# Registers for the experts of small tiles, an earlier last u product and earlier gathers in a graph and mixture-of-experts kernel

## The chip, the cores and the metric

The kernel runs on one NeuronCore of a Trainium2 chip. Five engines work side by side and wait for each other by semaphores: TensorE (PE; its weight loads are shown as PEld), VectorE (DVE), ScalarE (ACT), GpSimd (POOL) and SyncE (SP), which issues transfers. The metric is the time of one execution on the device in microseconds.

## The reference

Two layers, each added to its input. `x` is 4096 rows of 256 numbers, `adj` a 4096 x 4096 matrix, mostly zero.

```python
def gnn(cur, inc_m):                       # cur = layernorm(x)
    head = (inc_m > 0).astype(inc_m.dtype)
    head = head / max(sqrt(sum(head * head, axis=-1)), 1e-12)
    inc = inc_m + head
    return (inc @ cur) / sum(inc, axis=-1)

def ffn(x):                                # x = layernorm(x + gnn(...))
    probs = softmax(x @ router_w.T)        # 8 experts
    weights, chosen = top_k(probs, 2)
    weights = weights / (sum(weights) + 1e-9)
    h = relu(einsum('lc,efc->lef', x, w1) + b1)      # 256 -> 1024
    out = einsum('lef,ecf->lec', h, w2) + b2         # 1024 -> 256
    return sum(out[chosen] * weights)
```

## The kernel before, in words

**Precision.** Each float32 operand is split into a high and a low float16 part, and a product is three matmuls (high by high, low by high, high by low).

**Adjacency stage.** 32 row tiles `t` of 128 rows, each in two halves `h`. ScalarE makes a mask (`positive`, `make_mask`) and the high part; VectorE makes the low part (`make_low`), counts the mask's ones (`counts`), turns the counts into a row scale (`head_scale`), scales the mask by it (`add_mask`) and adds the high part (`add_high`): that sum is u. PE takes for each row tile a mask pass, a high pass, a low pass, and the u pass of the row tile before (`period`, `u_pass`); the u pass of row tile 31 stands alone behind the loop. `residual` divides and adds x, `variances` and `norm_rows` normalise a pair of row tiles, `rows_high` and `rows_low` split it for a table of rows in DRAM. PE turns the pair (`turn`) and multiplies by the router (`router`), VectorE chooses two experts per row (`less_max`, `first_choice`, `second_choice`), PE ranks the rows within each expert (`ranks`), VectorE turns ranks into places (`list_places`), and GpSimd scatters row number and gate into a table in DRAM (`scatter`), a quad of four row tiles at a time. Beside it SyncE brings the experts' weights in 32 chunks into `stage`; `weight_high` and `weight_low` split them; `chunks_of(t)` says which chunks are due at row tile t. Chunks of the experts 2 to 7 go back to DRAM (`store_split`) and are loaded (`load_expert`) where the adjacency lay, once it is used up.

**Expert stage.** 40 tiles j = 2m + b: 31 of 256 rows, then 9 of 128 rows ("singles"). The first 6 (`EARLY`) are filled from the first 6 quads alone, before the last two are routed. For a tile, SyncE loads its list from the table (`load_list`), VectorE copies the row numbers (`tokens`), GpSimd gathers the rows (`gather`), PE transposes them (`x_turn`), ScalarE copies them out of PSUM (`x_parts`), PE does the first products (`hidden`, 48 matmuls), ScalarE bias and ReLU, VectorE the split (`h_parts`), PE the second products (`second`, 48 or 24 matmuls), VectorE bias and gate (`outputs`), and GpSimd adds the rows to the output (`put`). PE's order is `hidden(j)`, `x_turn(j + 1)`, `second(j - 1)`. Lists and tiles from j = 6 on are known after the last quad's scatter, for which SyncE waits (L480).

**What sets the order.** Every engine's list is written out by hand and is worked off in order; the middle of the expert stage is a loop on each engine. An expert's number is a value in SBUF: PE, ScalarE and VectorE load it into a register at the start of `hidden` (L731, L1372), `second` (L1413) and `outputs`, and address weights by it. `hidden` also waits for the weights of that expert (L1373, L1374), up to a number that it works out from the register; `wait` with such a number is recorded as L318. The split rows of a tile lie in one of four buffers (`row_buffer`): tiles 0 to 3 have one each, later ones take turns in two. Tiles 0 to 5 share one PSUM bank for the second products, so `second(j)` waits there until `outputs(j - 1)` has read it:

```python
                early = isinstance(j, int) and j < EARLY
                bank = early_yp if early else yp[b]
                wait(pe, y_ready, j if early else j - 1)
```

A list can be copied once it has landed:

```python
                wait(dve, listed_in[b], 16 * (m + 1))
```

Of the kernel before, what the change touches and what calls it, by code (L numbers as in the profile page):

```python
# [20 lines left out]
P = 128  # L21
# [53 lines left out]
def moe_gnn_kernel(nc, x, adj_u, w_all, b1_t, b2_r, rw_t, out):  # L75


    with ExitStack() as ctx:
# [54 lines left out]
        xg = [a[:, b, :].rearrange("p (s d) -> p s d", s=SUB) for a in (stage_h, stage_l) for b in range(2)]  # L133
        y_out = [stage[:, b, 0:SUB * D].rearrange("p (s d) -> p s d", s=SUB) for b in range(2)]
# [202 lines left out]
        def row_buffer(m, b):  # L337

            j = 2 * m + b
            return j if isinstance(j, int) and j < 4 else b  # L340
# [5 lines left out]
        def gathered(j):  # L346

            m, b = (j // 2, j % 2) if isinstance(j, int) else (None, None)
            if m is None:
                return None  # L350
            if j < 4:
                return 16 * SUB
            pairs = (PAIRS - b + 1) // 2 - 1
            return 16 * (SUB * min(m, pairs) + max(0, m - pairs))
# [6 lines left out]

        def chunks_of(t):

            return [t] if t < 4 else [4, 5] if t == 4 else [t + 1] if t < NT - 1 else []
# [5 lines left out]
        def _(sp):  # L370
# [76 lines left out]
            for t in range(NT):  # L447
                for h in range(2):
                    if t < NT - 2:
                        sp.wait_ge(low_ready, 2 * t + h + 1)  # L450
                        load_unit(2 * t + h + 4)
                if t % 2 and t >= 3:
                    p = (t - 3) // 2
                    store_rows(p)
                    if p + 2 < NPAIR:
                        sp.wait_ge(rows_out, 32 * (p + 1))
                        load_x(p + 2)
                for c in chunks_of(t):
# [5 lines left out]
                if t == NT - 2:  # L464
                    sp.wait_ge(tiles_ready, 2)
                    sp.wait_ge(table_put, 16 * (8 * EQ + 1))
                    for j in range(EARLY):
                        load_list(j // 2, j % 2)
# [24 lines left out]
        def _(pool):  # L493
# [43 lines left out]
            def gather(m, b):  # L537
# [44 lines left out]
            step(3)  # L582
# [10 lines left out]
        def _(act):  # L593
# [147 lines left out]
            def x_parts(m, b):  # L741
                j = 2 * m + b
                wait(act, xt_ready, j + 1)
                wait(act, h1_ready, 4 * (j - 1))
                n = 2 * DC * rows_of(j)
                act.activation(xs[b][:, 0:n], (early_xT if isinstance(j, int) and j < EARLY else xT[b])[:, 0:n],
# [6 lines left out]
            x_parts(0, 0)  # L753
            var_root(NPAIR - 1)
# [3 lines left out]
            x_parts(0, 1)  # L758
# [24 lines left out]
        def _(dve):  # L783
# [305 lines left out]
            def tokens(m, b):  # L1089
# [8 lines left out]
                wait(dve, xg_in[k], 0 if isinstance(j, int) and j < 4 else 16 * SUB * (m - 1))  # L1098
# [62 lines left out]
            for t in range(NT):  # L1161
# [5 lines left out]
                if t == NT - 1:  # L1167
                    for j in range(4):
                        tokens(j // 2, j % 2)
# [23 lines left out]
                if t == NT - 3:  # L1193
                    early_tiles()
            residual(NT - 1)
# [35 lines left out]
        def _(pe):  # L1231
# [131 lines left out]
            u_pass(NQ - 1, 3)  # L1363

# [4 lines left out]
            def hidden(m, b, between=None):  # L1369
                j = 2 * m + b  # L1370
                n = rows_of(j)
                e = pe.value_load(tile_expert[0:1, bass.ds(j, 1)], min_val=0, max_val=E - 1)  # L1372
                wait(pe, w_in[0], W_LOADED * (e // 2) + W_LOADED)  # L1373
                wait(pe, w_in[1], W_LOADED * ((e + 1) // 2) + W_LOADED)  # L1374
                wait(pe, xs_ready, j + 1)
                for q in range(4):
# [5 lines left out]
                    for f in range(2 * q, 2 * q + 2):  # L1382
                        o = h1[q][:, (f % 2) * n:(f % 2 + 1) * n]
                        for c in range(DC):
                            x_high, x_low = (xs[b][:, (h * DC + c) * n:(h * DC + c + 1) * n]
# [7 lines left out]
            def x_turn(m, b):  # L1393
# [3 lines left out]
                wait(pe, xg_in[k], gathered(j) if isinstance(j, int) else 16 * SUB * m)  # L1397
# [11 lines left out]
            def second(m, b):  # L1409
# [3 lines left out]
                e = pe.value_load(tile_expert[0:1, bass.ds(j, 1)], min_val=0, max_val=E - 1)  # L1413
# [13 lines left out]
                ins.then_inc(yp_ready, 1)  # L1427

# [24 lines left out]
            with pe.Fori(3, PAIR_LAST) as m:  # L1453
# [35 lines left out]
```

## Time and profile before

| | us |
|---|---|
| median of 3 runs | 954.92 |
| lowest, highest | 953.99, 955.45 |
| the profiled execution | 953.83 |
| its span, first to last instruction | 951.6 |
| PE, PEld busy | 887.0, 782.8 |
| DVE, ACT, POOL busy | 725.6, 618.4, 293.6 |
| mean granted clock of PE | 0.991 |

The span is what the profile shows; some 2 us lie around it. A row of a timeline has the start, the time and the engine of an instruction, its line in the kernel, the tensors it writes and reads and a count; in brackets stands how long its engine had stood idle and what ended that. "issue" is time for which the profile shows no cause. An engine name with q is the engine's sequencer, which works on registers, waits and addresses.

### The profile page before, as it was taken

The page shows a single profiled execution, that of the slowest core. Times are in us where ns is not written, and L with a number is a line of the kernel's source. Part 1 is how long each engine was busy: PE and PEld are TensorE (multiplying, and loading weights), DVE is VectorE, ACT ScalarE, POOL GpSimd, SP SyncE. Part 2 cuts the span into 40 slices and gives each one's busy share as a digit, 9 for nine tenths or more (in the row PEclk, how much of TensorE's full clock was granted, in tenths as well). Part 3 has the DMA queues.
Part 4 walks back from the last instruction along what each step waited for, and adds up shares of the span by engine and source line. Part 5 has one row for each costly group of instructions (what it writes and reads, how often), then busy time and mean ns, then how long its engine had stood idle before and what let it go on. Part 6 is the DMA issues. An engine that isn't in the chain of part 4 may idle for free.

```text
span 951.6 us, 24513 instructions
## 1 busy us (share of the span) xinstructions
PE 887.0 (93%) x8304; PEld 782.8 (82%) x8305; DVE 725.6 (76%) x1571; ACT 618.4 (65%) x843; POOL 293.6 (31%) x225
## 2 busy tenths in 40 slices
PE   0689999999999999999997899999999999999985
PEld 0378888888888888888885788898888898888764
DVE  5889999999999999999997675765555555555443
ACT  4899999999999999999981433344333443334331
POOL 1000000404004050040504563555544555544421
PEclk9899999999999999999998999999999999999999
DMA  9636567786787868878655963332322233322211
GB/s 337 252 111 217 197 229 224 191 288 196 219 308 180 298 193 268 275 179 284 183 162 206 280 199 41 58 50 44 55 50 44 44 47 52 55 39 38 43 30 23
DMA packets 62264, 147.25 MB, mean 155 GB/s; under 512 B 13792, under 2 KB 39776, under 8 KB 52352
## 3 DMA queue, kind: packets, MB, share of 16 engines
q1 hardware_dynamic: 46448, 127.53, 42.2%
q0 software_dynamic: 15760, 19.02, 12.4%
q8 instruction: 30, 0.49, 0.2%
q14 instruction: 26, 0.21, 0.1%
HBM read 115.33 MB, written 31.19 MB: 154 GB/s over the span
## 4 chain that ended last, share of the span: by engine, by line
PE 75%; DVE 12%; issue 4%; ACT 4%; DMA 3%; POOL 1%; SPq 1%; POOLq 0%; ACTq 0%; DVEq 0%
PE PS L1280 10%; PE PS L1250 9%; PE PS L1262 9%; PE PS L1269 9%; PE PS L1388 6%; PE PS L1424 6%; PE PS L1426 6%; PE PS L1425 6%; PE PS L1390 6%; PE PS L1389 5%; DVE W L841 2%; DVE W L861 1%; PE PS L1405 1%; DVE W L867 1%; DMA W<-adj_u 1%
## 5 line engine op out<-in xcount | busy, mean ns | idle before, releaser
L736 ACT ACTIVATE R<-PS,b 128x256 f32<-128x256 f32 (+1 forms) x320 | 126.5, 446 | 251.0 <-PE PS L1390 244.6
L562 POOL DMA_INDIRECT out<-stage,dest x71 | 124.4, 1752 | 177.8 <-DVE stage L1139 93.0
L527 POOL DMA_INDIRECT table<-entry,slots x64 | 91.0, 1422 | 270.3 <-DVE slots L965 253.2
L1388 PE MATMUL PS<-R,W 128*128 128x256 f16 (+1 forms) x640 | 167.0, 262 | 6.3 <-issue 5.1
L1390 PE MATMUL PS<-R,W 128*128 128x256 f16 (+1 forms) x640 | 167.0, 262 | 0.0
L1389 PE MATMUL PS<-R,W 128*128 128x256 f16 (+1 forms) x640 | 166.0, 261 | 0.0
L1424 PE MATMUL PS<-W,R 128*128 x568 | 155.0, 273 | 5.8 <-DVE R L1111 5.0
L1426 PE MATMUL PS<-W,R 128*128 x568 | 154.9, 273 | 0.0
L1425 PE MATMUL PS<-W,R 128*128 x568 | 154.9, 273 | 0.0
L841 DVE SCALAR_TENSOR_TENSOR W<-W 128x2048 f16<-128x2048 f32 x64 | 145.7, 2283 | 4.5 <-ACT W L629 4.2
L618 ACT ACTIVATE W<-W 128x2048 bf16<-128x2048 f32 x64 | 121.7, 1902 | 13.2 <-DMA W<-adj_u 13.2
L1250 PE MATMUL PS<-R,W 128*128 128x257 f16 x1024 | 119.9, 275 | 9.7 <-ACT R L605 6.5
L1280 PE MATMUL PS<-R,W 128*128 128x256 f16 x1024 | 118.6, 275 | 6.3 <-DVE W L867 6.3
L622 ACT ACTIVATE W<-W 128x2048 f16<-128x2048 bf16 x64 | 121.8, 1903 | 0.1
L1262 PE MATMUL PS<-R,W 128*128 128x257 f16 x1024 | 120.5, 274 | 0.0
L1269 PE MATMUL PS<-R,W 128*128 128x257 f16 x1024 | 120.4, 273 | 0.0
L1250 PEld LDWEIGHTS PS<-R,W 128*128 128x128 f16 x1024 | 100.6, 98 | 24.0 <-ACT R L605 6.8
L629 ACT ACTIVATE W<-W 128x2048 f16<-128x2048 f32 x64 | 118.6, 1903 | 0.0
L1280 PEld LDWEIGHTS PS<-R,W 128*128 128x128 f16 x1024 | 100.3, 98 | 19.0 <-DVE W L867 6.5
L1269 PEld LDWEIGHTS PS<-R,W 128*128 128x128 f16 x1024 | 100.2, 99 | 12.2
L1262 PEld LDWEIGHTS PS<-R,W 128*128 128x128 f16 x1024 | 99.1, 98 | 12.3
L1111 DVE TENSOR_TENSOR R<-R 128x512 f16<-128x512 f32 (+1 forms) x160 | 101.5, 634 | 5.5
(199 smaller groups left out, 1225.1 us busy)
## 6 DMA issues: line engine op xcount, KB each, us to landing
W<-adj_u SPq DMA_DIRECT2D x64, 1024.0 KB, 7.9
stage<-w_all SPq DMA_DIRECT2D x32, 512.0 KB, 5.1
W<-w_split SPq DMA_DIRECT2D x12, 1024.0 KB, 12.6
w_split<-stage_h SPq DMA_DIRECT2D x24, 256.0 KB, 3.2
w_split<-stage_l SPq DMA_DIRECT2D x24, 256.0 KB, 3.4
W<-x SPq DMA_DIRECT2D x4, 1024.0 KB, 11.0
x1t<-x SPq DMA_DIRECT2D x16, 256.0 KB, 2.9
xn_rows<-xnt_hl SPq DMA_DIRECT2D x16, 256.0 KB
```

Source lines behind the costliest of these rows:

```text
L736: ins = act.activation(h32[:, f * n:(f + 1) * n], h1[q][:, (f % 2) * n:(f % 2 + 1) * n], ACT.Relu, scale=H_UP / (W_UP * CUR_UP), bias=b1[: ...
L841: dve.scalar_tensor_tensor(low[t % 2][h], adj_sb[:, n % 4, :], ADJ_UP, high[t % 2][h], ALU.mult, ALU.subtract).then_inc(low_ready, 1)
L1250: ins = pe.matmul(o, mu[r][h][:, jj * P:(jj + 1) * P], ch[:, jt, 0:D + 1], start=(jt == 0), stop=(jt == NT - 1))
L1262: pe.matmul(o, high[r % 2][h][:, jj * P:(jj + 1) * P], ch[:, jt, 0:D + 1], start=(jt == 0), stop=False)
L1269: ins = pe.matmul(o, low[r % 2][h][:, jj * P:(jj + 1) * P], ch[:, h * UJ + jj, 0:D + 1], start=False, stop=False)
L1280: ins = pe.matmul(o, mu[r][h][:, jj * P:(jj + 1) * P], cl[:, jt, :], start=False, stop=(jt == NT - 1))
L1388: pe.matmul(o, w1h, x_high, start=(c == 0), stop=False)
L1389: pe.matmul(o, w1h, x_low, start=False, stop=False)
L1390: ins = pe.matmul(o, w1l, x_high, start=False, stop=(c == DC - 1))
L1424: pe.matmul(o, hh[b][:, fs], w2h, start=(f == 0), stop=False)
L1425: pe.matmul(o, hl[b][:, fs], w2h, start=False, stop=False)
L1426: ins = pe.matmul(o, hh[b][:, fs], w2l, start=False, stop=(f == FC - 1))
```

## The change

In words:

- `chunks_of`: from row tile 8 on the weight chunks are due one row tile earlier (two at row tile 8, none at 30).
- SyncE issues the lists of the first six tiles ahead of the chunks of row tile 30.
- VectorE: at row tile 31 the row numbers of four tiles are copied ahead of the low parts; `residual(30)`, `rows_low(14)` and `second_choice(6)` come behind u. The copies for the tiles 6 and 7 come together, ahead of `outputs(1, 0)`.
- PE: tile 0's transposes lie between the halves of the last u pass, tile 1's behind it; `ranks(6)` lie in the middle of tile 0's first products.
- The x parts of the tiles 0 and 1 lie in `stage`, not where the u pass still reads; ScalarE makes both ahead of tile 0's ReLUs.
- Tiles 0 to 7 use four row buffers in turn; GpSimd gathers for 6 and 7 ahead of the puts of 2 and 3. That pair of tiles leaves PE's loop.
- For the 128-row tiles PE loads an expert once, in the middle of an earlier second product, and keeps it for both products; the waits for weights are constants ahead of them.

```diff
+        first_xs = [stage[:, 1, (1 - b) * CH // 2:(2 - b) * CH // 2].bitcast(F16) for b in range(2)]
...
-            return j if isinstance(j, int) and j < 4 else b
+            return j % 4 if isinstance(j, int) and j < 8 else b
...
-            return [t] if t < 4 else [4, 5] if t == 4 else [t + 1] if t < NT - 1 else []
+            return [t] if t < 4 else [t + 1] if 4 < t < 8 else [t + 2] if 8 < t < NT - 2 else {4: [4, 5], 8: [9, 10]}.get(t, [])
...
+                if t == NT - 2:
+                    sp.wait_ge(tiles_ready, 2)
+                    sp.wait_ge(table_put, 16 * (8 * EQ + 1))
+                    for j in range(EARLY):
+                        load_list(j // 2, j % 2)
                 for c in chunks_of(t):
...
-                elif isinstance(j, int) and j < 6:
+                elif isinstance(j, int) and j < 8:
                     waits_apart(pool, (tok_ready, j + 1), (xt_ready, j - 3))
...
-            step(3)
+            gather(3, 0)
+            gather(3, 1)
+            put(1, 0)
+            put(1, 1)
...
             x_parts(0, 0)
+            x_parts(0, 1)
             var_root(NPAIR - 1)
             hidden(0, 0)
             rows_high(NPAIR - 1)
             copy_turned(NPAIR - 1)
-            x_parts(0, 1)
...
+            for j in range(4):
+                tokens(j // 2, j % 2)
+            make_low(NT - 1, 0)
+            counts(NT - 1)
+            make_low(NT - 1, 1)
+            head_scale(NT - 1)
+            for h in range(2):
+                add_mask(NT - 1, h)
+            for h in range(2):
+                add_high(NT - 1, h)
+            residual(NT - 2)
+            rows_low(NPAIR - 2)
+            second_choice(NQ - 2)
             residual(NT - 1)
...
             h_parts(1, 1)
+            tokens(3, 0)
+            tokens(3, 1)
             outputs(1, 0)
             h_parts(2, 0)
             outputs(1, 1)
-            tokens(3, 0)
             h_parts(2, 1)
             outputs(2, 0)
-            tokens(3, 1)
             single_tiles()
...
-            def u_pass(q, r):
+            def u_pass(q, r, between=None):
                 t, o = 4 * q + r, acc[r % 2][:, 0:D]
                 for h in range(2):
+                    if h == 1 and between:
+                        between()
...
-                e = pe.value_load(tile_expert[0:1, bass.ds(j, 1)], min_val=0, max_val=E - 1)
-                wait(pe, w_in[0], W_LOADED * (e // 2) + W_LOADED)
-                wait(pe, w_in[1], W_LOADED * ((e + 1) // 2) + W_LOADED)
+                if n == P:
+                    e = expert
+                else:
+                    e = load_expert_of(j)
+                    wait(pe, w_in[0], W_LOADED * (e // 2) + W_LOADED)
+                    wait(pe, w_in[1], W_LOADED * ((e + 1) // 2) + W_LOADED)
...
+                        if s == 0 and f == FC // 2 and next_single:
+                            following = load_expert_of(next_single)
...
+            u_pass(NQ - 1, 3, between=lambda: x_turn(0, 0))
+            x_turn(0, 1)
             pe.wait_ge(tiles_ready, 2)
-            x_turn(0, 0)
-            ranks(NQ - 2)
-            hidden(0, 0)
+            hidden(0, 0, between=lambda: ranks(NQ - 2))
             turn(NPAIR - 1)
-            x_turn(0, 1)
...
-            for j in range(2 * PAIR_LAST, TILES):
-                step(j // 2, j % 2, more=j + 1 < TILES)
-            second(LAST, 1)
+            for b in range(2):
+                pe.wait_ge(w_in[b], W_LOADED * E // 2)
+            hidden(PAIR_LAST, 0)
+            x_turn(PAIR_LAST, 1)
+            expert = {PAIRS: second(PAIR_LAST - 1, 1, next_single=PAIRS)}
+            for j in range(PAIRS, TILES):
+                hidden(j // 2, j % 2, expert=expert[j])
+                following = j + 1 if j + 1 < TILES else None
+                if following:
+                    x_turn(following // 2, following % 2)
+                expert[j + 1] = second((j - 1) // 2, (j - 1) % 2, expert=expert.get(j - 1), next_single=following)
+            second(LAST, 1, expert=expert[TILES - 1])
```

## Rows read from the trace of the kernel before

**Rows 1.** The page: busy time and share by engine; the group of the low parts.

```profile
PE 887.0 (93%) x8304; PEld 782.8 (82%) x8305; DVE 725.6 (76%) x1571; ACT 618.4 (65%) x843; POOL 293.6 (31%) x225
...
L841 DVE SCALAR_TENSOR_TENSOR W<-W 128x2048 f16<-128x2048 f32 x64 | 145.7, 2283 | 4.5 <-ACT W L629 4.2
```

**Rows 2.** PE's waits from 500 us on: us in total, times, longest.

```profile
PE PS L1280 <- DVE W L867: 6.3, 1, 6.3
PE PS L1388 <- issue: 5.1, 8, 2.2
PE PS L1424 <- DVE R L1111: 5.0, 9, 0.7
...
PE PS L1388 <- ACT R L746: 1.2, 1, 1.2
...
PE PS L1288 <- ACT diag L641: 0.5, 1, 0.5
```

**Rows 3.** Stretches: us; busy PE, PEld, DVE, ACT, POOL; clock; DMA share, GB/s.

```profile
100.00:480.00 380.00, 380.00 (x3522) 340.42 (x3519) 365.16 (x668) 354.64 (x369) 75.20 (x50) 1.00 0.75 232
...
518.60:524.00 5.40, 5.38 (x37) 4.21 (x38) 1.15 (x2) 0.00 (x0) 0.79 (x1) 0.69 1.03 424
...
610.00:860.00 250.00, 250.00 (x2379) 224.86 (x2377) 142.70 (x321) 97.24 (x206) 130.88 (x92) 1.00 0.30 48
```

**Rows 4.** VectorE's timeline at row tile 31, 500 to 520 us.

```profile
501.60 1.22 DVE L872 SCALAR_TENSOR_TENSOR stage_l<-stage,stage_h 128x1024 f16<-128x1024 f32 x1
...
510.65 0.17 DVE L1099 COPY tok<-listed 128x2 int32<-128x2 int32 x1 [1.26 <-DMA listed<-table]
...
515.09 2.34 DVE L861 TENSOR_TENSOR W<-W,scale_row 128x2048 f16<-128x2048 f16 x2
517.35 2.35 DVE L867 TENSOR_TENSOR W<-W 128x2048 f16<-128x2048 f16 x2
```

**Rows 5.** PE's timeline: last u, second products of tile 3, transposes of tile 6.

```profile
518.62 5.29 PE L1280 MATMUL PS<-R,W 128*128 128x256 f16 x32 [6.26 <-DVE W L867]
...
573.75 0.27 PE L1424 MATMUL PS<-W,R 128*128 x1
...
585.13 0.62 PE L1405 MATMUL PS<-ident,stage_h 128*128 128x128 f16 x8 [0.74 <-DMA stage_h<-xn_rows,tok]
586.05 0.28 PE L1424 MATMUL PS<-W,R 128*128 x1 [0.30 <-issue]
```

**Rows 6.** SyncE's timeline: the list loads of tiles 0 to 5, then of 6 and 7.

```profile
505.31 5.98 SPq L437 DMA_DIRECT2D listed<-table  x6
...
571.58 1.64 SPq L437 DMA_DIRECT2D listed<-table  x2
```

**Rows 7.** GpSimd's timeline, the last scatter; VectorE's, the outputs of tile 3.

```profile
564.40 0.96 POOL L527 DMA_INDIRECT table<-entry,slots  x1 [0.30 <-issue]
...
579.29 0.69 DVE L1134 SCALAR_TENSOR_TENSOR stage<-PS,b 128x512 f32<-128x512 f32 x1 [3.43 <-PE PS L1426]
```

**Rows 8.** Gathers (L553) at 537 to 543, then 600 to 840; chain, a list landing.

```profile
DMA to landing us min/median/max: 11.2/11.4/11.7
...
DMA to landing us min/median/max: 2.7/2.8/3.4
...
508.71 1.91 DMA listed<-table
```

**Rows 9.** PE's sequencer at L1372 and L318, near 890: ns min/median/max; first, last start.

```profile
L1372 PEldq TENSOR_LOAD <-tile_expert x1: 300/300/300, 890.1 to 890.1; - x1
...
L318 PEldq FUSED_REGOPS  x2: 91/98/104, 890.7 to 891.0; - x2
```

**Rows 10.** PE's timeline over one 128-row tile.

```profile
891.34 0.23 PE L1388 MATMUL PS<-R,W 128*128 128x128 f16 x1 [0.52 <-issue]
...
896.44 0.28 PE L1424 MATMUL PS<-W,R 128*128 x1 [0.50 <-DVE R L1111]
...
899.55 0.23 PE L1388 MATMUL PS<-R,W 128*128 128x128 f16 x1 [0.32 <-issue]
```

More of the change, by code:

```diff
@@ L346, in gathered @@
         def gathered(j):
[L348 to L354, printed above, removed]
+            k = row_buffer(j // 2, j % 2)
+            return 16 * sum(rows_of(i) // P for i in range(j + 1) if row_buffer(i // 2, i % 2) == k)
         def puts_before(j):
@@ L360, in puts_before, with row_halves @@
             return 16 * SUB * j
+        def row_halves(m, b):
+            j = 2 * m + b
+            return first_xs[b] if isinstance(j, int) and j < 2 else xs[b]
         def chunks_of(t):
-            return [t] if t < 4 else [4, 5] if t == 4 else [t + 1] if t < NT - 1 else []
+            return [t] if t < 4 else [t + 1] if 4 < t < 8 else [t + 2] if 8 < t < NT - 2 else {4: [4, 5], 8: [9, 10]}.get(t, [])
         block = ctx.enter_context(nc.Block())
@@ L463, in _ @@
                         load_w(c + 2)
[L464 to L468, printed above, removed]
             for b in range(2):
@@ L744, in x_parts @@
                 wait(act, h1_ready, 4 * (j - 1))
+                if isinstance(j, int) and j < 2:
+                    act.wait_ge(wlow_ready, E * NCH)
                 n = 2 * DC * rows_of(j)
-                act.activation(xs[b][:, 0:n], (early_xT if isinstance(j, int) and j < EARLY else xT[b])[:, 0:n],
+                act.activation(row_halves(m, b)[:, 0:n], (early_xT if isinstance(j, int) and j < EARLY else xT[b])[:, 0:n],
                                ACT.Copy).then_inc(xs_ready, 1)
@@ L1097, in tokens @@
                     return
-                wait(dve, xg_in[k], 0 if isinstance(j, int) and j < 4 else 16 * SUB * (m - 1))
+                wait(dve, xg_in[k], gathered(j) - 16 * SUB if isinstance(j, int) else 16 * SUB * (m - 2))
                 dve.tensor_copy(tok[k][:, :], listed[:, bass.ds(j, 1), :, 0].rearrange("p a s -> p (a s)")
@@ L1160, in _ @@
                 cur_low(g)
-            for t in range(NT):
+            for t in range(NT - 1):
                 if t > 0:
@@ L1166, in _ @@
                     make_low(t, 1)
-                if t == NT - 1:
-                    for j in range(4):
-                        tokens(j // 2, j % 2)
                 if t % 2 and t >= 3:
@@ L1362, in _, with load_expert_of, hidden @@
                 body(q)
-            u_pass(NQ - 1, 3)
             def part(e, which, f0, n):
                 return W[:, bass.ds(e, 1), which * MATS + f0:which * MATS + f0 + n].rearrange("p a n -> p (a n)")
-            def hidden(m, b, between=None):
+            def load_expert_of(j):
+                return pe.value_load(tile_expert[0:1, bass.ds(j, 1)], min_val=0, max_val=E - 1)
+            def hidden(m, b, between=None, expert=None):
                 j = 2 * m + b
                 n = rows_of(j)
-                e = pe.value_load(tile_expert[0:1, bass.ds(j, 1)], min_val=0, max_val=E - 1)
-                wait(pe, w_in[0], W_LOADED * (e // 2) + W_LOADED)
-                wait(pe, w_in[1], W_LOADED * ((e + 1) // 2) + W_LOADED)
+                if n == P:
[4 more added lines that the diff above has]
+                    wait(pe, w_in[1], W_LOADED * ((e + 1) // 2) + W_LOADED)
                 wait(pe, xs_ready, j + 1)
@@ L1396, in x_turn @@
                 n = rows_of(j)
-                wait(pe, xg_in[k], gathered(j) if isinstance(j, int) else 16 * SUB * m)
+                wait(pe, xg_in[k], gathered(j) if isinstance(j, int) else 16 * SUB * (m - 1))
                 early = isinstance(j, int) and j < EARLY
@@ L1407, in x_turn, with second @@
                 ins.then_inc(xt_ready, 1)
-            def second(m, b):
+            def second(m, b, expert=None, next_single=None):
                 j = 2 * m + b
                 n = rows_of(j)
-                e = pe.value_load(tile_expert[0:1, bass.ds(j, 1)], min_val=0, max_val=E - 1)
+                e = load_expert_of(j) if expert is None else expert
+                following = None
                 early = isinstance(j, int) and j < EARLY
@@ L1427, in second @@
                 ins.then_inc(yp_ready, 1)
+                return following
             def step(m, b, more=True):
@@ L1452, in _ @@
             pe.wait_ge(tiles_ready, 4)
-            with pe.Fori(3, PAIR_LAST) as m:
+            step(3, 0)
+            step(3, 1)
+            with pe.Fori(4, PAIR_LAST) as m:
                 step(m, 0)
```

2 lines of the change are left out of this document (1 added, 1 removed).

## The prediction

> **What bounds the kernel now.** I read the page's busy shares first: PE is busy for 93% of the span [rows 1], so only PE's idle time and what sets it can be won. Then the busy times by stretch: in the adjacency stage (100 to 480 us) and in the 256-row expert tiles (610 to 860 us) PE is busy without a gap [rows 3]. The change doesn't shorten PE's work there, so those stretches keep their time. The list of PE's waits from 500 us on names what is left: 6.3 us before the last row tile's u product (L1280), 5.1 us before first products (L1388), 5.0 before second products (L1424), 1.2 on ScalarE's x parts, 0.5 before the spread (L1288) [rows 2]; waits on gathers (L1405) are in [rows 5]. They lie in two places, the turn from adjacency to experts (512 to 600 us) and the nine 128-row tiles at the end. The change works on both.
>
> **Turn, the u product.** Before it VectorE runs, in this order: split of the last weight chunk at 501.60, low parts, token copies up to 510.65 (the last waits 1.26 us for its list), rows_low and choices, then mask scaling at 515.09 and the sum u at 517.35 [rows 4]; PE stands 6.26 us and goes on at 518.62. The change splits that chunk a row tile earlier, so SyncE, which in before issued the lists at 505.31 behind that chunk's stores [rows 6], is free a row tile (some 14 us) sooner and the lists lie there when VectorE asks. It also moves choices, rows_low and the previous residual behind u. In the new order VectorE starts the copies at 501.6, takes 0.4 for them (four of 0.17 [rows 4], overlapping), 4.5 for two low parts (2.28 each [rows 1]), 0.6 for the head scale (three small steps), then 2.3 and 2.3 (L861, L867 [rows 4]): u's halves at 510.5 and 511.6. PE finishes its low pass near 512, so it waits for neither: 6.3 us go. Two smaller ones go with them: counts stand 0.8 us earlier, so the 0.5 us wait of the spread goes; and the granted clock, 0.69 on average from 518.6 to 524 after PE had stood [rows 3], stays up. PE's 32 matmuls of u took 518.62 to 523.75; the steady spacing of such matmuls is 0.11 us, 32 of them 3.5: another 1.6.
>
> **Turn, the first tiles.** Tile 0's transposes now lie between u's halves and its x parts in the staging buffer, so ScalarE converts beside u's second half: the 1.2 us wait goes. Tile 1's x parts come right after, ahead of tile 0's ReLUs; in before they stood behind four ReLUs and two copies, and PE waited 2.2 us for them (the longest "issue" wait of L1388 [rows 2], which ScalarE's queue explains). Sum so far: 6.3 + 0.5 + 1.6 + 1.2 + 2.2 = 11.8. New here is that VectorE does the choices of quad 6 and the residual later, and list_places(6), which now waits for ranks in the middle of tile 0, stands ahead of norm_rows(15); I make xn ready at 521.9 and PE at its transposes at 522.0. That is no margin; I take 0.3 off (0 to 1.5): **11.5**. Second products of tile 3, at 573.75 in before [rows 5], could then start at 562.2.
>
> **Turn, the gathers of tiles 6 and 7.** With four row buffers they are issued as soon as the lists are known, not behind the outputs of tiles 3 and 4. In before PE stood 0.74 us for tile 6's rows, its transposes took 0.62, at 573.3 without a wait 0.45, and 0.30 passed behind them [rows 5]: by start times 1.4 us with what lies between; tile 7 repeats it (597.47, 598.49) with 1.5: **2.9** go.
>
> **Turn, the new wait.** tokens(3, 0) and tokens(3, 1) now stand on VectorE ahead of outputs(1, 0). VectorE works in order, and these copies need lists that SyncE loads only when the last scatter into the table has landed. In before the last scatter was issued at 564.40; SyncE issued list 6 at 571.58 and list 7 1.2 us later [rows 6, 7], VectorE copied the first behind tile 3's scaling that began at 579.29 [rows 7], and nobody waited. Now everything before is 11.6 us earlier: scatters issued from 543.4 to 552.8, VectorE at tokens(3, 0) at 553.4. Behind that stand outputs(1, 0), and behind these PE's second products of tile 3, because the first six tiles share one PSUM bank (y_ready). When does the table land? From 564.40 to 570.5 (1.06 us of register work ahead of 571.58) it took 6.1 us in before [rows 6, 7], after the expert weights' loads had ended near 560. With the change the scatters fall inside those loads, which start 2.5 us later (rows_low(14) is behind u now). The only indirect DMAs that the trace shows under that load are the gathers of 537 to 543 us, which landed after 11.4 us against 2.8 later [rows 8]. So 6.1 to 11.4; both rows are equally near, I take the middle, 8.7: table at 561.5, list 7 issued at 563.8, landed 1.9 later [rows 8], tile 2's output 1.6 after that (an estimate: two copies, L1134 of 0.69 [rows 7], two of L1139): 567.3. PE waits from 562.2 to 567.3, **5.1 us** (2.5 to 7.8; nothing if the scatter lands 5 us sooner), and as the wait of 6.26 us brought the clock down, I add 1.6: **6.7 lost**.
>
> The Trainium skill, "DMA: Bandwidth & Descriptors", section "SWDGE vs HWDGE vs iDMA", says that each DMA engine goes round robin between the queues that GpSimd's and SyncE's transfers use. The 11.4 against 2.8 us agrees. By that rule alone the scatters, queued behind weight packets, would take the upper end, and the sum would be 2.7 us worse than mine, 941.9.
>
> **128-row tiles.** Here PE's sequencer is the bound. Before the first products at 891.34 it loads the expert at 890.1, computes two register values for the weight waits (890.7, 891.0) and waits at 891.1 [rows 9]: 1.0 us, of which 0.4 is the two waits' arithmetic and 0.6 the load. Before the second products it is a load again, 0.6 us, while PE stands from the transposes to 896.44 with 0.50 idle [rows 10]. The profile lays that to VectorE (L1111), but the hidden parts which it needs are those of the tile before, done a whole tile earlier. Matmuls on dynamic weights take the sequencer about 0.083 us each (three in 0.25), so in first products of 128 columns it gets no lead, and in the second (0.109 each on PE) about 0.6 us a tile. From first product to first product a tile takes 8.2 (891.34 to 899.55). With the change the two weight waits are constants ahead of the loop (0.4 less), the expert is loaded once, amid the preceding second products (0.6 moved, so not won), and not again for its own second (0.6 won): 1.0 us a tile where nothing else limits it; PE itself needs about 6.9 at the spacings seen. Seven tiles (33 to 39) win 1.0; tile 31's second products win about 0.7 and the last one's 0.3: **8.0**. Lower bound 2 (if the load amid the second products costs PE as much as both did), upper 9.7 (all of the L1424 waits of 5.0, L1388's 2.9 beyond the one of 2.2, and 0.2 per start at 9 tiles that these leave out). The chain at the end goes on unshortened: the last put waits for the one before to land, and both move with PE.
>
> **At nothing.** Chunk 10 at row tile 8: 1.1 us more on VectorE and 1.0 on ScalarE there, less at row tile 30. VectorE is busy 365 of 380 us in this stage [rows 3]; its u came over 3 us before PE's need at tiles 8 and 9 by the start times of L867 and L1280, so the cover holds; without it 1.1 once. Tile 3's pair taken out of PE's and GpSimd's loops adds instructions, no work. GpSimd's puts of tiles 2 and 3 stand behind two gathers more, 2.6 us each pair; their next reader, outputs of tile 4, comes 14 us later.
>
> **Sum.** 11.5 + 2.9 - 6.7 + 8.0 = 15.7. The profiled execution took 953.8 (span 951.6 and 2.2 around it), the median of the runs is 1.1 above; from the median 954.9: **939.2 us**.
>
> **Rivals.**
> 1. The lists land in time: no new wait, 22.4 won, 932.5. For it: under steady load 2.8 us [rows 8]. Against: 6.1 us even when loads had ended.
> 2. The sequencer is hidden anyway, and PE's gaps in the 128-row tiles come from what the profile names (VectorE, L1111): only 2 won there, 945.2. For it: the row's own releaser. Against: the order of the program, and the loads' start times just before PE's.
> 3. Slower: VectorE's in-order wait for the lists grows until it eats everything. Without it 22.4 are won, its clock price is 1.6; it turns the kernel slower by 0.2% (1.9) when PE waits 22.7 us, that is, when the table lands 26 us after its last scatter (579). Twice the longest landing seen (11.7), so 957 at least, improbable.
> 4. The turn gains less since xn, ranks and residual arrive in another order: half of the 11.8, 945.
>
> **Chances.** Forecast (a wait of 2 to 9 us at tile 3) 0.57; rival 1 0.18; rival 2 0.12; rival 4 0.10; rival 3 0.03. The range from 932 to 946 leaves out the third rival and the outer ends of the others. Under 0.2% (1.9 us) can't be told from no change; cases 2 and 4 together could end there, 0.03; slower 0.03; faster 0.94.
>
> **What would show it.** Right: no L1280 wait and a clock of 1.00 through u; first products of tile 1 without "issue" wait; L1405 without waits at tiles 6 and 7; a wait of VectorE at its token copies on the list DMA, with PE idle some 5 us before the second products of tile 3; 7.2 us from tile to tile at the end, with one expert load in each. Wrong: PE at tile 3 without wait (then rival 1), 8.2 still at the end (rival 2), PE idle before the transposes of the last row pair (rival 4), or anything in 610 to 860 us.

## The result, and the profile after

The changed kernel takes 946.90 us (median of four runs, 945.87 to 947.71) against 955.18 us (953.99 to 955.67): ratio 0.9917, 95% interval 0.9901 to 0.9933. It is faster by 8.3 us, where 15.7 were forecast, and the time lies 0.9 us above the upper end of the range. The profiled execution took 945.87 us, its span is 943.7 us.

The first view is the list of PE's waits from 500 us on in the changed kernel (us in total, times, longest), beside which [rows 2] are to be held.

```profile
PE PS L1449 <- DVE stage L1145: 13.3, 1, 13.3
PE PS L1449 <- issue: 2.6, 9, 0.5
PE PS L1410 <- DVE num L888: 0.6, 1, 0.6
PE PS L1410 <- DMA W<-w_split: 0.6, 1, 0.6
```

Of [rows 2] the waits of the turn are gone: none before the u products (now L1298), none for ScalarE's x parts, none for gathers (L1427). Those of the 128-row tiles are down to 2.6 us (second row). Two of 0.6 us have come before the first products of tiles 0 and 1, the second laid to a weight load. One wait of 13.3 us has come. PE's timeline places it (start, us, engine, line, count, idle time before and its releaser):

```profile
510.94 1.91 PE L1298 MATMUL PS<-R,W 128*128 128x256 f16 x16
...
562.03 0.61 PE L1427 MATMUL PS<-ident,stage_h 128*128 128x128 f16 x8
...
575.97 0.39 PE L1449 MATMUL PS<-W,R 128*128 x1 [13.33 <-DVE stage L1145]
```

Behind the transposes of 562.03 PE could have begun the second products of tile 3 at 562.64; in the kernel before they begin at 573.75 [rows 5]. So the turn did win 11.1 us, and then PE stood until 575.97, later than before. The chain of waits, which follows the last work back, says through what (start, us, what):

```profile
553.05 14.27 DMA table<-entry,slots
567.57 0.28 SPq L436
568.40 0.38 SPq L438
568.93 0.27 SPq L436
569.66 3.61 DMA listed<-table
574.18 0.29 issue
574.47 0.70 DVE stage L1140
575.47 0.36 DVE stage L1145
575.97 0.39 PE PS L1449
```

From the issue of the last scatter (553.05, forecast 552.8) its rows took 14.27 us to land in the table. Then SyncE issued lists 6 and 7, the second took 3.61 us to land (forecast 1.9), and VectorE copied the row numbers and made the output that PE waited for. VectorE's timeline shows that it stood all that time at the two token copies, with the output queued behind them:

```profile
573.13 0.34 DVE L1105 COPY tok<-listed 128x2 int32<-128x2 int32 x2 [19.36 <-DMA listed<-table]
```

The stretches (us; busy PE, PEld, DVE, ACT, POOL; granted clock; DMA share, GB/s) show the scatter's surroundings and the price on the clock:

```profile
548.00:554.00 6.00, 6.00 (x61) 5.43 (x60) 5.60 (x13) 3.75 (x8) 4.78 (x5) 1.00 1.08 379
554.00:560.00 6.00, 6.00 (x58) 5.38 (x56) 0.00 (x0) 1.13 (x3) 3.20 (x3) 1.00 1.08 163
560.00:566.00 6.00, 2.64 (x29) 2.24 (x26) 0.00 (x0) 3.14 (x7) 0.00 (x0) 1.00 0.89 100
566.00:572.00 6.00, 0.00 (x0) 0.00 (x0) 0.00 (x0) 0.00 (x0) 0.00 (x0) 0.51 0.78 202
572.00:578.00 6.00, 2.03 (x10) 1.48 (x11) 4.00 (x11) 0.00 (x0) 3.28 (x4) 0.50 0.21 48
578.00:584.00 6.00, 6.00 (x49) 5.02 (x48) 3.72 (x8) 0.00 (x0) 3.83 (x3) 0.85 0.60 89
```

Two things stand here. While the scatter lands (554 to 566) the DMA engines are about as busy as just before (1.08 and 0.89 against 1.08 from 548 to 554) and move 163 and 100 GB/s instead of 379. And PE, idle from 562.64, is granted half its clock (1.2 of 2.4 GHz) and keeps that when it resumes: 2.03 us of work at 0.50 and 6.00 at 0.85 cost 1.0 + 0.9 = 1.9 us.

At the end, two neighbouring 128-row tiles are told apart by the transposes ahead of their second products; first the kernel before, then the changed one:

```profile
887.13 0.38 PE L1405 MATMUL PS<-ident,stage_h 128*128 128x128 f16 x4
...
895.55 0.38 PE L1405 MATMUL PS<-ident,stage_h 128*128 128x128 f16 x4
```

```profile
894.04 0.38 PE L1427 MATMUL PS<-ident,stage_h 128*128 128x128 f16 x4
...
901.35 0.38 PE L1427 MATMUL PS<-ident,stage_h 128*128 128x128 f16 x4
```

A tile takes 7.31 instead of 8.42 us; over six such gaps in a row the means are 7.33 and 8.36. The account in spans: 11.1 (turn) + 2.9 (gathers) + 9.1 (first product of tile 31 to the end: 76.75 against 85.85 us) - 13.3 - 1.9 = 7.9, and 951.6 - 943.7 is 7.9.

### The profile page after: what moved, and what is told of

Its sections match the earlier page's. It is cut to its first block, busy times and chain, and to the rows that moved or that the text cites. A ratio compares the mean times of both kernels' runs of the same rounds, so it can differ in the third digit from the quotient of the medians.

```text
span 943.7 us, 24451 instructions
## 1 busy us (share of the span) xinstructions
PE 883.5 (94%) x8304; PEld 783.1 (83%) x8305; DVE 725.1 (77%) x1571; ACT 618.5 (66%) x843; POOL 294.7 (31%) x225
## 4 chain that ended last, share of the span: by engine, by line
PE 81%; DVE 8%; DMA 4%; ACT 3%; issue 2%; POOL 1%; SPq 0%; POOLq 0%; DVEq 0%
PE PS L1285 10%; PE PS L1278 10%; PE PS L1298 10%; PE PS L1266 10%; PE PS L1410 7%; PE PS L1449 6%; PE PS L1450 6%; PE PS L1451 6%; PE PS L1412 6%; PE PS L1411 6%; DVE W L847 2%; DMA table<-entry,slots 2%; PE PS L1427 1%; PE PS L1326 1%; DMA W<-adj_u 1%
## 5 line engine op out<-in xcount | busy, mean ns | idle before, releaser
L1449 PE MATMUL PS<-W,R 128*128 x568 | 155.8, 274 | 15.9 <-DVE stage L1145 13.3
L1412 PE MATMUL PS<-R,W 128*128 128x256 f16 (+1 forms) x608 | 156.9, 261 | 0.0
L1410 PE MATMUL PS<-R,W 128*128 128x256 f16 (+1 forms) x608 | 156.7, 261 | 0.0
L1411 PE MATMUL PS<-R,W 128*128 128x256 f16 (+1 forms) x608 | 156.0, 260 | 0.0
L1298 PE MATMUL PS<-R,W 128*128 128x256 f16 x1024 | 117.2, 273 | 0.0
L1298 PEld LDWEIGHTS PS<-R,W 128*128 128x128 f16 x1024 | 99.7, 98 | 11.5
## 6 DMA issues: line engine op xcount, KB each, us to landing
W<-w_split SPq DMA_DIRECT2D x12, 1024.0 KB, 15.2
```

Source lines behind the costliest of these rows:

```text
L1298: ins = pe.matmul(o, mu[r][h][:, jj * P:(jj + 1) * P], cl[:, jt, :], start=False, stop=(jt == NT - 1))
L1410: pe.matmul(o, w1h, x_high, start=(c == 0), stop=False)
L1411: pe.matmul(o, w1h, x_low, start=False, stop=False)
L1412: ins = pe.matmul(o, w1l, x_high, start=False, stop=(c == DC - 1))
L1449: pe.matmul(o, hh[b][:, fs], w2h, start=(f == 0), stop=False)
```

## Experiments

The kernel before was timed beside each group of runs at 955.15 to 955.66 us. Theory: the early token copies put VectorE's list wait ahead of an output, and the list is late because the last scatter falls beside weight loads. Rivals: the copies' place is innocent; the scatter is slow by itself; the gaps of the 128-row tiles come from VectorE.

### The place of the token copies

```
             h_parts(1, 1)
-            tokens(3, 0)
-            tokens(3, 1)
             outputs(1, 0)
             h_parts(2, 0)
             outputs(1, 1)
+            tokens(3, 0)
+            tokens(3, 1)
```

> The changed kernel with the two token copies of pair 3 moved on VectorE from ahead of both outputs of pair 1 to behind them. Theory A (the copies stand in order ahead of the row tile's output that TensorE's second product of tile 3 waits for, so the 19.4 us that they wait for the lists become 13.3 us of TensorE): that wait at tile 3 goes, and the copies still wait until some 573 us, so that the gather of tile 6 lands near 578 us and TensorE stands for at most about 5 us at its turn instead: 939 to 941 us, against 946.9 of the changed kernel. Theory B (the place of the copies does not matter; something else holds that output or the product): the wait at tile 3 stays near 13 us and the time near 947 us.

934.54 us (ratio to before 0.9790, 0.9774 to 0.9807), below A's range. The wait at tile 3 is gone, as A says, and PE's wait for tile 6's rows is not 5 but 0.7 us:

```profile
575.65 0.62 PE L1427 MATMUL PS<-ident,stage_l 128*128 128x128 f16 x8 [0.73 <-DMA stage_l<-xn_rows,tok]
```

The list was just as late (first list issued at 568.26, against 568.40 in the changed kernel); where the copies stand decides whether PE pays for it. Moving two copies behind the next three steps is worth 12.4 us, more than the whole change.

### Why the list is late

The table's wait, and the lists of tiles 6 to 9, ahead of the weights of experts 4 to 7:

```
+            store_rows(NPAIR - 1)
+            sp.wait_ge(tiles_ready, 4)
+            sp.wait_ge(table_put, 16 * (8 * NQ + 1))
+            for j in range(EARLY, 10):
+                load_list(j // 2, j % 2)
             sp.wait_ge(acc_done, NT)
             sp.wait_ge(u_ready, 2 * NT)
             for e in range(HE + 2, E):
                 load_expert(e)
-            store_rows(NPAIR - 1)
-            sp.wait_ge(tiles_ready, 4)
-            sp.wait_ge(table_put, 16 * (8 * NQ + 1))
...
```

> The changed kernel with the wait for the token table and the lists of tiles 6 to 9 moved on SP ahead of the weight loads of experts 4 to 7, so that the last scatter runs beside fewer loads. Theory A (the table lands 14.3 us after the last scatter's last issue because that scatter shares the DMA engines with the weight loads): the table lands about 6 us after its last issue, near 559 us, the list of tile 7 near 564 us, TensorE waits some 3 us at tile 3 instead of 13.3 and its clock is not halved: near 935 us. Theory B (the scatter's landing is slow by itself, by the puts and its own queue, whatever the loads do): the table lands near 567 us again, and the time is near 947 us. A third outcome: the experts now come too late, and TensorE waits for weights at the first product of tile 4 or 5, by whatever the table's landing exceeds 550 us.

936.27 us (0.9800, 0.9784 to 0.9816). From GpSimd's and SyncE's timelines of this run, the last scatter and the first list behind it, and the same two rows of the changed kernel:

```profile
553.68 0.96 POOL L530 DMA_INDIRECT table<-entry,slots  x1 [0.30 <-issue]
...
559.99 3.75 SPq L438 DMA_DIRECT2D listed<-table  x4
```

```profile
553.05 0.96 POOL L528 DMA_INDIRECT table<-entry,slots  x1 [0.30 <-issue]
...
568.40 31.52 SPq L438 DMA_DIRECT2D listed<-table  x21
```

6.3 us from issue to issue instead of 15.4, with the scatter and the put behind it unchanged: what stood beside it was the cause. PE's wait at tile 3 fell to 2.3 us. The scatter alone hardly shows on the DMA engines (a stretch of this run in which five of its eight parts were issued):

```profile
548.00:554.00 6.00, 6.00 (x61) 5.42 (x60) 5.43 (x15) 4.27 (x9) 4.55 (x5) 1.00 0.02 1
```

Both remedies together, with the copies behind the first output of pair 1, so two steps earlier than in the first run:

```
             h_parts(1, 1)
+            outputs(1, 0)
             tokens(3, 0)
             tokens(3, 1)
-            outputs(1, 0)
             h_parts(2, 0)
```

> The changed kernel with both remedies: the table's wait and the lists of tiles 6 to 9 ahead of experts 4 to 7 on SP, and the token copies of pair 3 behind the first output of pair 1 on VectorE. Theory A (place of the copies and late list, both): no wait at tile 3 and full clock there, 13.3 + 1.9 us less than the changed kernel: 931 to 932 us. Theory B (either remedy alone fails): no better than the better of the two runs with one remedy each.

937.99 us (0.9815, 0.9799 to 0.9832): no better than either alone, so theory A missed and B holds. Nothing waits at tile 3, but there is a new wait, and GpSimd's timeline gives its origin:

```profile
PE PS L1429 <- DMA stage_h<-xn_rows,tok: 5.8, 1, 5.8
```

```profile
581.58 1.56 POOL L565 DMA_INDIRECT out<-stage,dest  x1 [9.38 <-DMA out<-stage,dest]
...
593.60 1.73 POOL L565 DMA_INDIRECT out<-stage,dest  x1 [8.60 <-DMA out<-stage,dest]
595.63 1.64 POOL L565 DMA_INDIRECT out<-stage,dest  x1 [0.30 <-issue]
597.57 1.24 POOL L556 DMA_INDIRECT stage_h<-xn_rows,tok  x1 [0.30 <-issue]
```

Each put waits for the one before it to land. Beside the postponed weights GpSimd stood 9.4 and 8.6 us for that, and the gather of tile 8 queued behind them.

Fewer loads beside the scatter: expert 7 alone behind the lists, on the run with the copies later.

```
-            for e in range(HE + 2, E):
+            for e in range(HE + 2, E - 1):
                 load_expert(e)
             store_rows(NPAIR - 1)
             sp.wait_ge(tiles_ready, 4)
             sp.wait_ge(table_put, 16 * (8 * NQ + 1))
+            for j in range(EARLY, 10):
+                load_list(j // 2, j % 2)
+            for e in range(E - 1, E):
+                load_expert(e)
```

> The changed kernel with the token copies of pair 3 behind both outputs of pair 1 (as in the run that took 934.5 us) and the loads of expert 7 alone moved on SP behind the table's wait and the lists of tiles 6 to 9. Theory A (with 2 MB of weight loads less beside the last scatter the table lands earlier, near 561 us, and the last 0.7 us of wait at tile 6's turn go): 933.5 to 934 us. Theory B (the late loads slow the puts, and the gather of tile 8 behind them, as in the run with both remedies, where PE stood 5.8 us for it): 935 to 938 us.

939.68 us (0.9837, 0.9821 to 0.9854), beyond both ranges. Theory A missed: last scatter at 555.14, first list at 568.62, still 13.5 us. B has the kind right, but it is tile 6 that pays: its gather now runs beside expert 7's load, PE waits 4.3 us for it, and the granted clock falls:

```profile
PE PS L1431 <- DMA stage_l<-xn_rows,tok: 4.3, 1, 4.3
```

```profile
578.00:584.00 6.00, 3.98 (x23) 3.00 (x24) 0.40 (x3) 1.02 (x1) 2.68 (x3) 0.55 0.82 212
```

SyncE's timeline showed the last row pair's stores at 545.7, behind the weights, hence beside the scatter. The next run moves them ahead of experts 4 to 6:

```
+            store_rows(NPAIR - 1)
             sp.wait_ge(acc_done, NT)
             sp.wait_ge(u_ready, 2 * NT)
             for e in range(HE + 2, E - 1):
                 load_expert(e)
-            store_rows(NPAIR - 1)
```

> The run with expert 7 behind the lists (939.7 us, where the table still landed 12.3 us after its last scatter's issue, though two of the twelve weight loads were gone) with one step more: the stores of the last row pair (512 KB in 1 KB packets), which stood behind the weight loads on SP and so fell beside the last scatter, now stand ahead of the weights of experts 4 to 6. Theory A (any bulk transfer beside the last scatter holds it up, and in that run the row stores had taken the place of expert 7's weights): the table lands 5 to 8 us after the last scatter's issue. Theory B (the weight loads alone matter, and those of expert 6 still run): 11 us or more. The time follows from tile 6's rows, gathered beside expert 7's load: 936 to 940 us by either.

933.06 us (0.9761, 0.9744 to 0.9777), 3 us below what both theories gave; PE still waits 3.4 us for tile 6's rows. The last scatter and the first list behind it:

```profile
552.84 1.09 POOL L532 DMA_INDIRECT table<-entry,slots  x1 [0.30 <-issue]
...
562.19 5.16 SPq L438 DMA_DIRECT2D listed<-table  x4
```

9.4 us from issue to issue; without the 1.06 us of register work that the prediction read, 8.3 to the landing: just above A's 5 to 8, clear of B's 11. So the row stores beside the scatter count as the weights do; whether they hold it up themselves or by holding up the last weights was not told apart. From last scatter to first list the runs make a scale: 15.4 (all loads and stores beside it), 13.5 (less expert 7), 9.4 (and less the row stores), 6.3 (none), 7.2 in the kernel before, whose loads had just ended.

### What the early gathers are worth

The third edit undone, the rest kept:

```
-            return j % 4 if isinstance(j, int) and j < 8 else b
+            return j if isinstance(j, int) and j < 4 else b
...
             outputs(1, 1)
+            tokens(3, 0)
             h_parts(2, 1)
             outputs(2, 0)
+            tokens(3, 1)
...
-            gather(3, 0)
-            gather(3, 1)
-            put(1, 0)
-            put(1, 1)
+            step(3)
```

> The changed kernel with the third edit undone: gathers and token copies of tiles 6 and 7 where the kernel before has them, two row buffers from tile 4 on; the turn's new order and the registers stay. Theory A (the early token copies are what turned the late list into TensorE's wait, and the early gathers are worth the predicted 2.9 us at most): no wait at tile 3, waits of some 0.7 us each back at tiles 6 and 7: 946.9 - 13.3 - 1.9 + 2.9 = 934.6 us, or up to 1.5 less. Theory B (the list's lateness reaches TensorE also by the old order, as tile 6's rows are then needed before they are there): 5 us or more of wait at tile 6's turn, 937 us or more.

941.10 us (0.9871, 0.9840 to 0.9902; 939.7 to 945.8 in four runs). B holds:

```profile
PE PS L1424 <- DMA stage_h<-xn_rows,tok: 6.9, 2, 6.2
```

A turn that comes 11 us earlier catches the late list in the old order too, at tile 6. Against 934.54 us the early gathers are worth 6.6 us with the copies in a good place. In the changed kernel's own place they cost 946.90 - 941.10 = 5.8 us. Both figures are rough, as the four runs lie 6 us apart.

### The 128-row tiles

The edit alone, on the kernel before (the functions as in the diff above):

```
-                e = pe.value_load(tile_expert[0:1, bass.ds(j, 1)], min_val=0, max_val=E - 1)
...
+                if n == P:
+                    e = expert
...
+                        if s == 0 and f == FC // 2 and next_single:
+                            following = load_expert_of(next_single)
```

> The kernel before with the edit of the 128-row tiles alone: the expert is kept in a register for both products, its load stands in the middle of the product ahead, and the waits for weights are constant ones ahead of these tiles. Theory A (the gaps between these tiles are TensorE's own sequencer: register load, wait arithmetic): 8 to 9 us less than before, 946 to 947 us, as the stretch from the first of them to the end took 76.75 us in the changed kernel and 85.85 us in the one before. Theory B (VectorE, named as releaser of part of the gaps, takes over; the stretch got shorter by the other edits): 0 to 3 us less, 952 to 955 us.

945.89 us (0.9903, 0.9887 to 0.9920): 9.3 us less. A holds; this one edit is as good as the whole change. Its counterpart has the turn and the gathers without it:

```
-            for b in range(2):
-                pe.wait_ge(w_in[b], W_LOADED * E // 2)
-            hidden(PAIR_LAST, 0)
...
+            for j in range(2 * PAIR_LAST, TILES):
+                step(j // 2, j % 2, more=j + 1 < TILES)
+            second(LAST, 1)
```

> The changed kernel with the edit of the 128-row tiles undone: the turn's reordering and the early gathers alone. Theory A (the edits add up; the turn's 11 and the gathers' 3 us went into the list wait of 13.3 us and its 1.9 us of halved clock): 946.9 + 9.1 = 956 us, no faster than before. Theory B (the two halves of the change work on one another): the time lies well off 956, at 950 or below.

954.15 us (0.9987, 0.9973 to 1.0002; 951.3 to 957.3 in ten runs): no difference from before that these runs can tell. The sum misses by 1.9 us, less than its spread. Its one large wait is the same, 12.2 us.

One piece of the edit, constant waits for weights:

```
+                if n == TT:
-                wait(pe, w_in[0], W_LOADED * (e // 2) + W_LOADED)
-                wait(pe, w_in[1], W_LOADED * ((e + 1) // 2) + W_LOADED)
+                    wait(pe, w_in[0], W_LOADED * (e // 2) + W_LOADED)
+                    wait(pe, w_in[1], W_LOADED * ((e + 1) // 2) + W_LOADED)
...
+            for b in range(2):
+                pe.wait_ge(w_in[b], W_LOADED * E // 2)
```

> The kernel before with one piece of the 128-row edit: their waits for weights are two constant ones ahead of the loop; both register loads of a tile stay. The whole edit took 9.3 us off the kernel before. Theory A (the prediction's sizes: 0.4 us of wait arithmetic a tile, 0.6 us for the second load): about 9 x 0.4 = 3 to 4 us less, 951 to 952 us. Theory B (the second load, not the waits, was what the tiles waited for): within 1 us of before, 954 to 955 us.

951.91 us (0.9960, 0.9944 to 0.9977): 3.3 us less, within A. Two tiles' transposes:

```profile
895.59 0.38 PE L1406 MATMUL PS<-ident,stage_h 128*128 128x128 f16 x4
...
903.65 0.38 PE L1406 MATMUL PS<-ident,stage_h 128*128 128x128 f16 x4
```

8.06 us a tile. Over six gaps in a row the means are 8.36 in the kernel before, 8.01 here and 7.33 in the changed one: of 1.02 us won a tile 0.34 is the waits' arithmetic, and 0.68 goes with the loads, of which one is dropped and one moved. VectorE is still named as releaser here (first row). In the run with registers alone (second row) no wait is laid to it, though its work is the same, and 3.4 us are left, where one load is left. What goes with a load on PE's own sequencer was not VectorE's.

```profile
PE PS L1425 <- DVE R L1111: 4.8, 9, 0.7
```

```profile
PE PS L1433 <- issue: 3.4, 11, 0.6
```

The last load moved out as well, on the run with the copies later:

```
+            hidden(a, 0, ahead=(PAIRS, PAIRS + 1))
+            x_turn(a, 1)
+            second(a - 1, 1, ahead=(PAIRS + 2, PAIRS + 3))
...
-                expert[j + 1] = second((j - 1) // 2, (j - 1) % 2, expert=expert.get(j - 1), next_single=following)
+                second((j - 1) // 2, (j - 1) % 2, expert=singles[j - 1])
```

> The run with the token copies later (934.54 us), and the experts of the last ten tiles loaded into registers ahead, one or two in each product of the last 256-row tiles, so that no load stands in the 128-row tiles. Theory A (TensorE's sequencer bounds these tiles, as its first products go no faster than it issues them, and the one load that is left costs each tile its 0.2 to 0.5 us; in 256-row tiles a load hides behind longer products): 0.2 to 0.3 us a tile, 2 to 3 us in all, 931.5 to 932.5 us. Theory B (the loads hide already, or cost as much in the 256-row tiles): 934 to 935 us.

930.30 us (0.9732, 0.9716 to 0.9748): 4.2 us less, above A's 2 to 3. A 128-row tile, then a 256-row tile that carries four of the loads:

```profile
883.72 0.38 PE L1431 MATMUL PS<-ident,stage_h 128*128 128x128 f16 x4
...
890.42 0.38 PE L1431 MATMUL PS<-ident,stage_h 128*128 128x128 f16 x4
```

```profile
830.47 0.61 PE L1431 MATMUL PS<-ident,stage_h 128*128 128x128 f16 x8
...
842.04 0.61 PE L1431 MATMUL PS<-ident,stage_h 128*128 128x128 f16 x8
```

6.70 us a tile (mean of six 6.63 against 7.33), so the load amid the second products had cost 0.7 us, not the 0.2 to 0.5 that the named waits showed; the 256-row tile takes 11.57 us instead of 10.93. There a load costs 0.16 us.

### Loads spread out, and the best version

The weights of experts 4 to 7 behind all lists, one half for each tile begun, with the copies as in the run with both remedies:

```
+            for e in range(HE + 2, E):
...
+                sp.wait_ge(w_in[e % 2], W_LOADED * (e // 2 + e % 2))
+                for half in range(2):
+                    part = slice(half * EW // 2, (half + 1) * EW // 2)
+                    sp.wait_ge(xs_ready, 10 + 2 * (e - HE - 2) + half)
+                    sp.dma_start(W[:, e, part], w_split[:, e - HE, part]).then_inc(w_in[e % 2], 16)
```

> The run with both remedies (937.99 us) with the weights of experts 4 to 7 moved farther: behind all lists on SP, and each half of an expert only when ScalarE has made the x parts of one more tile (tiles 9 to 16). Theory A (that run lost 5.8 us since TensorE waited for the rows of tile 8, whose gather stood on GpSimd behind puts that landed in 10 us instead of 3 beside the weight loads): that wait goes, no wait at tile 3 comes back: 931 to 932.5 us. Theory B (the puts are slow there for another reason, or each paced load slows one put and gather as much): waits of TensorE for gathered rows remain in tiles 8 to 17, 935 us or more.

930.20 us (0.9739, 0.9722 to 0.9755), 0.8 below A's range. PE waits for no gather; GpSimd stands 3.0 us for the same landing that took 9.4:

```profile
573.84 1.63 POOL L569 DMA_INDIRECT out<-stage,dest  x1 [2.96 <-DMA out<-stage,dest]
```

> The paced run and the experts loaded ahead, together. Theory A (both hold and add up): 929 to 930 us. Theory B (one of the two fails): no better than the better of these two runs alone.

927.57 us (0.9703, 0.9686 to 0.9719): 2.6 us better than the paced run, 28.1 below the kernel before and 19.3 below the changed one, and 1.4 below A's range: both hold. By medians 2.6 of the 4.2 us that the loads ahead won before are seen here. In the two profiled executions the stretch from tile 29's transposes to the end is 4.0 us shorter, but tile 0's transposes, behind an adjacency stage that is the same in both kernels, come 1.4 us later. The pace is tied to this input's tiles: routing that needs a late expert within the first tiles would wait for weights that wait for tiles.

## Why the prediction was wrong, step by step

**The new list wait** is the step that failed: 5.1 us forecast (2.5 to 7.8), 13.3 measured, and 1.9 against 1.6 on the clock. Place, cause and chain were as written; its sizes were not. The landing was taken as 8.7 us, the middle of 6.1 and 11.4, and took 14.3: 5.6 us. The list's landing, taken as 1.9 from a quiet stretch, took 3.6: 1.7. The output took 2.7 instead of 1.6: 1.1. The last scatter was issued 0.2 later than forecast, and PE was ready 0.4 later. 5.1 + 5.6 + 1.7 + 1.1 + 0.2 - 0.4 is 13.3.

The upper end came from gathers, a transfer of another kind, and the prediction says that the trace shows no other indirect DMA under that load. It does: GpSimd's timeline of the kernel before has the last scatter of quad 6, and a put whose wait the profile lays to that scatter's landing.

```profile
536.36 0.96 POOL L527 DMA_INDIRECT table<-entry,slots  x1 [0.30 <-issue]
...
547.91 1.63 POOL L562 DMA_INDIRECT out<-stage,dest  x1 [5.12 <-DMA table<-entry,slots]
```

The put waits for VectorE's output, not for the table, so the row only dates the landing: some 11.4 us after the issue. By this row, of the same kind and under the same loads, 11.4 was the value to expect and not the upper end; that is 2.7 of the 5.6 us. The other 2.9 lie beyond every row of the kernel before. There the prediction let the loads start 2.5 us later and take no longer. They did start only 1.6 us later, but the last was issued 6.8 us later (550.2 against 543.4), and the median landing of a weight half is 15.2 us, against 12.6.

The Trainium skill, "DMA: Bandwidth & Descriptors", section "SWDGE vs HWDGE vs iDMA", with its queues served in turn, pointed to the worse end, and the sum by it was 941.9 us. The direction agrees with the scale from 6.3 to 15.4 us above; the measurement lies 5 us beyond that sum. The page's section "Specifications" says that transfers below 512 B are done as read-modify-write, and the scattered rows are two int32 long. The stretches at 100 and 163 GB/s would fit that, but a put and row stores were under way there too, and no run here changes the row's size.

**The turn, u product and first tiles:** 11.5 forecast, 11.1 measured. Two waits of 0.6 us, before the first products of tiles 0 and 1, stand where 0.3 had been taken off. The clock through u is 1.00.

**Gathers of tiles 6 and 7:** no wait in the changed kernel, 2.9 as forecast. But a term read from the old timing hid their real role: with the turn 11 us earlier they are worth about 6.6.

**128-row tiles:** 8.0 forecast, 9.1 measured in the span and 9.3 by the run alone. The mechanism, PE's sequencer, is shown; per tile 0.34 against 0.4 for the waits and 0.68 against 0.6 for the loads. That the moved load would not be won is shown too, by 0.7 us when it goes. The 6.9 us that the prediction took as PE's own need are too many, as tiles without a load take 6.63.

**At nothing:** 256-row tiles take 10.93 us in both kernels, as forecast.

**The rivals.** Lists in time (932.5): no, though 934.54 with the copies moved shows about what that was worth. Sequencer hidden (945.2): near the measured time for the wrong reason, refuted by the run with registers alone. The growing list wait: the right mechanism, but at 13.3 us it falls short of the 22.7 that it needed to make the kernel slower. A weaker turn: no.

## What to carry to other kernels

When a stage is moved earlier, everything that it passes keeps its old time: look at which transfers the moved work now shares the DMA engines with, and give a landing under a new load a range that goes well past the worst row seen. On an in-order engine a copy that waits for a late DMA belongs behind the work that others wait for. Bulk loads that are not needed soon are best spread out, as here they held up the scatter and the puts beside them, and the gathers queued behind those.

## What the runs showed of the hardware

A scatter of rows of 8 bytes, issued in eight parts, needs 6.3 us from last issue to the next list without bulk transfers and 15.4 beside them; puts needed 3.0 and 9.4 us of waiting. The loads lose as well: while scatter, put and row stores are under way they move 163 and 100 GB/s, at DMA shares of 1.08 and 0.89. The scatter by itself takes next to no share (0.02 in the run with the loads behind the lists), so what slows the loads is not shown.

Also unexpected, and harmless here, is the time of the first gathers' issue on GpSimd beside VectorE's low parts of the last row tile:

```profile
501.45 2.99 POOL L554 DMA_INDIRECT stage_h<-xn_rows,tok  x1 [26.69 <-DVE tok L1105]
...
510.83 0.95 POOL L554 DMA_INDIRECT stage_l<-xn_rows,tok  x1 [0.30 <-issue]
```

```profile
501.30 2.28 DVE L847 SCALAR_TENSOR_TENSOR W<-W 128x2048 f16<-128x2048 f32 x1
...
503.57 2.28 DVE L847 SCALAR_TENSOR_TENSOR W<-W 128x2048 f16<-128x2048 f32 x1
```

It is 2.99 us instead of 0.95, until 0.86 us after the first of these operations ends. The Trainium skill, "SBUF — State Buffer", section "SBUF: two separate sides", says that VectorE and GpSimd share a port pair which one of them holds for a whole instruction; the length of the first issue agrees with that. The second operation took its usual 2.28 us beside the rest of that issue, and no run here separates the two engines.

PE's granted clock falls to half while it stands (0.51 from 566 to 572 us) and is 0.85 on average in the stretch from 578 to 584, though PE works from 575.97 on.
